# Reordering ScalarE's queue and moving LN1's scale, rows and halves by a slot in a fused graph and expert kernel

## The chip, the cores and the metric

One NeuronCore of a Trainium2 chip runs the whole kernel in one launch. The metric is the device time in microseconds of that launch, the median of several runs. A profiled execution on the chip gives the rows below; its times are microseconds from the start of its span, durations are us unless marked ns. PE is TensorE, PEld its weight loads, DVE is VectorE, ACT is ScalarE, POOL is GpSimd, SP is SyncE.

## The reference

```python
def _layernorm(x, axis=-1, eps=1e-05):
    m = jnp.mean(x, axis=axis, keepdims=True)
    v = jnp.var(x, axis=axis, keepdims=True)
    return (x - m) / jnp.sqrt(v + eps)
...
        # _L0_gnn_ref(A, X, W, b): N = 1024 nodes, S = 25 neighbours
        mask = A != 0
        neg_inf = jnp.float32(-jnp.inf)
        pri = -jnp.arange(N, dtype=jnp.float32)
        scores = jnp.where(mask, pri, neg_inf)
        vals, idx = jax.lax.top_k(scores, S)
        valid = vals > neg_inf
        feats = jax.vmap(lambda x, i: x[i])(X, idx)
        feats = jnp.where(valid[..., None], feats, neg_inf)
        agg = feats.max(axis=2)
        degree = mask.sum(axis=-1)
        agg = jnp.where((degree <= S)[..., None], jnp.maximum(agg, 0.0), agg)
        h = jnp.concatenate([X, agg], axis=-1)
        out = jax.nn.relu(jnp.einsum('bnf,fo->bno', h, W) + b)
...
        # _L0_ffn_ref: 16 experts, hidden 256, the two best per token
        logits = jnp.einsum('bsd,de->bse', x, gate_w) + gate_b
        probs = jax.nn.softmax(logits, axis=-1)
        top_probs, top_idx = jax.lax.top_k(probs, 2)
...
    x = x + _L0_gnn_ref(adj, _layernorm(x, axis=-1), L0_gnn_W, L0_gnn_b)
    x = x + _L0_ffn_ref(_layernorm(x, axis=-1), L0_ffn_gate_w, L0_ffn_gate_b, L0_ffn_w1, L0_ffn_w2, L0_ffn_w3)
```

x is (8, 1024, 128) in float32, adj (8, 1024, 1024) in int32. So for every node the first 25 neighbours in index order are found, the elementwise maximum of their normalised features is taken, a linear layer with relu and a residual gives x1, and x1 passes, normalised again, through the two best of 16 experts.

## The kernel before

**Chunks.** The graph stage runs 16 chunks, two per batch: chunk k = 2b (h = 0) and k = 2b + 1 (h = 1), 512 nodes each. `chunks` (line 276) has the first and the last apart and a loop over b between them. "Odd chunk" below is one with h = 1.

**Slots.** The first 8 neighbours of a node are gathered from memory by GpSimd (`gather`, line 499, 8 indirect DMAs of 128 rows for each of four groups i, 32 per chunk). The other 17 are 17 slots: for slot s a one-hot matrix of "rank equals s + 9" (128 x 4096) selects the neighbour by a matrix product. `slot_product` (line 1120) does 16 matmuls into one of five PSUM banks, and VectorE's `take_max` (line 820) folds the bank into agg.

**Who makes the one-hots.** VectorE makes 11 of 17 with one compare (`make_onehot`, line 810). ScalarE makes slots 1, 4, 7, 10, 13 and 16 in two passes over two halves each: `distances` (line 570, absolute value, line 577), four slots ahead, and `finish_onehot` (line 580, relu, line 585), three ahead. The ring of one-hots has five places, so a piece of slot s waits until TensorE is done with slot s - 5, near the border of two chunks with another one.

**What rides along.** In slots of chunk k the previous chunk is finished (`fin`): its maximum merged (slot 3), the linear layer (5), x1 and LN2's statistics on VectorE (6), LN2's root on ScalarE (`root2`, slot 7), its scale on VectorE (`ln2_scale`, slots 8 or 10), the normalised payload on ScalarE (`apply2`, line 624), the transposes of it on TensorE (`transpose_x2`, line 1158, slot 10 for h = 0 and 13 for h = 1), ScalarE's eviction (`evac_x2`), and the logits on TensorE (slot 12 or 15). The next one is prepared (`prep`): adjacency rows counted and ranked on VectorE, and in odd chunks LN1 of the next batch: statistics (`ln1_stats`, slot 8), root on ScalarE (`root1`, slot 9), scale on VectorE (`ln1_scale`), rows on ScalarE (`apply1`, line 592), the high halves in f16 on ScalarE (`hi_part`, line 603), the low halves on VectorE (`lo_part`, line 805). Slot 0 of the next chunk waits for the low halves (`s_parts`). SyncE stores the rows to `feat`, from which GpSimd gathers.

**What sets the order.** Every engine has one queue, written out by its `slots` function: the constants of lines 46 to 51 say in which slot a step stands. Within a slot the order of the code holds. On VectorE a slot is: one-hot of slot s + 3, the steps above in the order of `slots` (line 981), among them `near_reduce` (line 766) in slots 4, 9, 12 and 15, which waits for the gathers of group i, and last `take_max`. `lo_part` stands behind `near_reduce` in that list, so in the same slot it comes after it. On GpSimd (line 520) a batch is 32 gathers of the even chunk, 16 of the odd one, 16 scatters of the batch before, and the 16 other gathers; it starts on the odd chunk's when VectorE has written `nb_row` in slot 12 of the even chunk (line 761).

Of the kernel before, what the change touches and what calls it, by code (L numbers as in the profile page):

```python
# [19 lines left out]
def build(nc, x, adj, W, bias, gate_w, gate_b, w1, w2, w3, out):  # L20
# [6 lines left out]
    P = 128  # L27
    B, N, C = x.shape
    NE, _, HID = w1.shape
    NB = N // P  # L30
    CH = 512
# [14 lines left out]
    COUNT_AT, FIND_AT, ROWS_AT = (0, 2, 5, 10), (1, 3, 7, 11), 12  # L46
    REDUCED = (4, 9, 12, 15)
    MERGE_AT, GNN_AT = 3, 6
    ROOT2_AT, SCALE2_AT, PAY_AT, X2_AT, LOGIT_AT, LOGITS_AT = 7, (8, 10), (9, 12), (10, 13), (12, 15), (12, 16)
    LN1_AT, ROOT1_AT, SCALE1_AT, XS_AT, HI_AT, LO_AT = 8, 9, 10, 11, 12, 14  # L50
    ROUTE_AT, POSITIONS_AT = 13, 16
    EPS = 1e-5
    SCALE = 4096.0
# [27 lines left out]
    with ctx:  # L81
# [485 lines left out]
        def _(act):  # L567
# [20 lines left out]
            def root1(b):  # L588
                act.wait_ge(s_ln1, LN1 * b + LN1_VAR)
                act.activation(std1[:, 1, :], std1[:, 0, :], ACT.Sqrt).then_inc(s_std1, 1)  # L590

            def apply1(k, b):

                act.wait_ge(s_ln1, LN1 * (b + 1))
                wait(act, s_xt, k - 1)
                wait(act, s_parts, k)
                wait(act, s_feat, 16 * b)
                for t in range(NB):
                    last = act.activation(xs[:, t, :], xin[:, t, :], ACT.Identity, bias=std1[:, 3, t:t + 1],  # L599
                                          scale=std1[:, 2, t:t + 1])  # L600
                last.then_inc(s_xs, 1)

            def hi_part(k, b):
                act.wait_ge(s_xs, b + 1)
                wait(act, s_slot, S * (k - 1))
                act.activation(xparts[:, 0, :, 0, :], xs[:, :, :], ACT.Copy).then_inc(s_hi, 1)

            def second_chunk(k):

                act.wait_ge(s_parts, k)  # L610
                wait(act, s_slot, S * (k - 1))
                act.activation(xparts[:, 1, :, :, :], xparts[:, 0, :, :, :], ACT.Copy)
                wait(act, s_xt, k - 1)
                act.activation(xs_2[:, :, :], xs[:, CT:NB, :], ACT.Copy).then_inc(s_parts, 1)

            def evac_xs(k):
                act.wait_ge(s_xt, k + 1)
                act.activation(xs_t[:, :], fin_ps[:, :], ACT.Copy).then_inc(s_xtev, 1)

            def root2(k):  # L620
                act.wait_ge(s_ln2, LN2 * k + LN2_VAR)
                act.activation(std2[:, 1, :], std2[:, 0, :], ACT.Sqrt).then_inc(s_std2, 1)

            def apply2(k, h):

                act.wait_ge(s_ln2, LN2 * (k + 1))
                act.wait_ge(s_col, k + 1)
                for t in range(CT):
                    last = act.activation(pay[:, :, h, t, 0:C], x1[:, CT * k + t, :].unsqueeze(1).broadcast_to([P, 2, C]),  # L629
                                          ACT.Identity, bias=std2[:, 3, t:t + 1], scale=std2[:, 2, t:t + 1])  # L630
                last.then_inc(s_pay, 1)

            def evac_x2(k):
                act.wait_ge(s_x2t, k + 1)
                act.activation(x2_t[:, :], fin_ps[:, :], ACT.Copy).then_inc(s_x2tev, 1)

            def slots(k, b, h, prep, fin):
                for s in range(S):
                    if fin and s == 1:
                        evac_xs(k - 1)  # L640
                    if fin and s == ROOT2_AT:
                        root2(k - 1)
                    if fin and s == PAY_AT[h]:
                        apply2(k - 1, 1 - h)
                    if fin and s == X2_AT[h]:
                        evac_x2(k - 1)
                    if prep and h and s == ROOT1_AT:
                        root1(b + 1)
                    if prep and h and s == XS_AT:
                        apply1(k + 1, b + 1)  # L650
                    if prep and h and s == HI_AT:
                        hi_part(k + 1, b + 1)
                    if prep and not h and s == HI_AT:
                        second_chunk(k + 1)
                    for step, ahead in ((finish_onehot, s + AHEAD), (distances, s + AHEAD + 1)):
                        if ahead in ACT_SLOTS:
                            step(k, h, ahead)
                        elif prep and ahead - S in ACT_SLOTS:
                            step(k + 1, 1 - h, ahead - S)

            root1(0)
            apply1(0, 0)
# [2 lines left out]
            for s in range(AHEAD + 1):  # L665
                if s in ACT_SLOTS:
                    distances(0, 0, s)
                    if s < AHEAD:
                        finish_onehot(0, 0, s)
            chunks(act, slots)  # L670
            evac_xs(NCHUNK - 1)
            root2(NCHUNK - 1)
# [608 lines left out]
```

## Time and profile before

| what | value |
|---|---|
| median of 3 runs | 1379.12 us (1378.08 to 1379.67) |
| the profiled execution | 1377.88 us, of it span 1376.1 us |
| PE busy | 1237.8 us (90%) |
| DVE busy | 1090.1 us (79%) |
| POOL busy | 1011.7 us (74%) |
| ACT busy | 962.3 us (70%) |
| one half of a pass of ScalarE (lines 577, 585) | 1993 and 1989 ns |
| POOL waits for stored features | 45.1 us, 3 times, the longest 36.6 us |
| store of the features, issue to landing | 6.1 us |
| chain that ended last | PE 60%, DVE 15%, issue 11%, SP's queue 5% |

The span is one number, the busy shares are averages over two stages: the chunks (44 to 1075 us) and the experts behind them. A busy TensorE is not the bound by itself; what a wait costs is read at the place where it stands.

### The profile page before, as it was taken

Reading aid. Unit: us, or ns where it says so; the run is one execution under the profiler, and the core shown is the slowest. Engines: PE = TensorE matmul, PEld = TensorE weight load, DVE = VectorE, ACT = ScalarE, POOL = GpSimd, SP = SyncE. Lnnn points to the kernel's source line nnn. Section 1 sums busy time; section 2 is a strip of 40 time slices with the busy share of each in tenths; the row PEclk is TensorE's granted clock in tenths of the full one; section 3 lists DMA queues with packets and bytes.
Section 4 is the critical chain, followed back from the end, with each engine's and each line's share of the span. In section 5 each row is a group of like instructions: output and inputs, shape, how many; then the busy total and the mean of one; then the engine's idle time right before and its main releaser. Section 6 shows DMA issues by size and latency. Waiting matters only on the chain.

```text
span 1376.1 us, 25536 instructions
## 1 busy us (share of the span) xinstructions
PE 1237.8 (90%) x6928; PEld 713.8 (52%) x6929; DVE 1090.1 (79%) x2069; ACT 962.3 (70%) x1028; POOL 1011.7 (74%) x949
## 2 busy tenths in 40 slices
PE   0899999999989998999899989998999489999960
PEld 0344454445545454445444444444554289999960
DVE  7879898979898988989798979898967555555549
ACT  1886978698778878796879597869877145555530
POOL 1678687887788788878787888788777088877860
PEclk9999999999999999999999999999999789999985
DMA  9634234334243334334342424343371123333339
GB/s 265 156 92 125 73 104 93 101 103 110 74 129 94 90 87 120 86 94 109 96 107 71 124 78 107 81 114 86 81 217 46 32 72 96 94 92 88 92 97 321
DMA packets 178978, 147.92 MB, mean 107 GB/s; under 512 B 85080, under 2 KB 157152, under 8 KB 178912
## 3 DMA queue, kind: packets, MB, share of 16 engines
q1 hardware_dynamic: 145376, 91.56, 24.8%
q0 software_dynamic: 25088, 51.50, 13.7%
q10 hardware_dynamic: 8448, 4.20, 1.0%
q14 instruction: 50, 0.41, 0.1%
q8 instruction: 16, 0.26, 0.1%
HBM read 97.80 MB, written 32.59 MB: 95 GB/s over the span
## 4 chain that ended last, share of the span: by engine, by line
PE 60%; DVE 15%; issue 11%; SPq 5%; ACT 3%; POOL 3%; DMA 2%; DVEq 1%; POOLq 0%; ACTq 0%
PE slot L1131 49%; PE slot L1229 4%; DVE onehot L817 3%; DVE agg L827 2%; SPq L410 2%; POOL pair_rows L558 1%; ACT xs L599 1%; SPq L414 1%; DVE onehot L1109 1%; DVE onehot L1114 1%; ACT pay L629 1%; PE fin_ps L1167 1%; PE fin_ps L1238 1%; SPq L367 1%; PE rk_ps L1238 1%
## 5 line engine op out<-in xcount | busy, mean ns | idle before, releaser
L1131 PE MATMUL slot<-onehot,xparts 128*128 128x512 f16 x4352 | 961.5, 381 | 38.2 <-DVE onehot L817 38.1
L505 POOL DMA_INDIRECT near<-feat,nb_row x512 | 662.9, 1295 | 216.4 <-issue 152.4
L1131 PEld LDWEIGHTS slot<-onehot,xparts 128*128 128x128 f16 x4352 | 427.6, 99 | 539.4 <-issue 49.1
L585 ACT ACTIVATE onehot<-onehot,one 128x2048 f16<-128x2048 f16 x192 | 372.7, 1989 | 0.0
L827 DVE TENSOR_TENSOR agg<-slot,agg 128x512 f32<-128x512 f32 x256 | 174.8, 683 | 99.2 <-PE slot L1131 96.2
L577 ACT ACTIVATE onehot<-rank_t,slot_bias 128x2048 f16<-128x2048 f16 x96 | 186.8, 1993 | 79.8 <-PE slot L1131 79.7
L577 ACT ACTIVATE onehot<-shared,slot_bias 128x2048 f16<-128x2048 f16 x96 | 186.6, 1992 | 66.2 <-PE slot L1131 56.3
L516 POOL DMA_INDIRECT dispatched<-pay,pos_i x128 | 163.5, 1278 | 69.6 <-issue 38.7
L558 POOL DMA_INDIRECT pair_rows<-onehot,pair_i x144 | 145.0, 1007 | 35.3 <-POOL pair_i L549 23.7
L1229 PE MATMUL slot<-onehot,xs 128*128 128x128 f32 x1152 | 156.7, 280 | 2.8 <-DVE xs L1066 2.7
L733 DVE TENSOR_TENSOR_SCAN shared<-shared 128x1024 f16<-128x1024 f16 x64 | 146.7, 2292 | 2.2
L1229 PEld LDWEIGHTS slot<-onehot,xs 128*128 128x128 f32 x1152 | 142.4, 195 | 5.3 <-ACT onehot L683 3.3
L817 DVE TENSOR_SCALAR onehot<-rank_t 128x4096 f16<-128x4096 f16 x88 | 110.1, 1252 | 14.7 <-PE slot L1131 14.7
L1072 DVE TENSOR_TENSOR onehot<-slot,onehot 128x256 f32<-128x256 f32 x144 | 61.1, 425 | 69.7 <-PE fin_ps L1238 34.9
L817 DVE TENSOR_SCALAR onehot<-shared 128x4096 f16<-128x4096 f16 x88 | 109.2, 1242 | 7.6 <-DMA shared<-shared 7.6
L688 ACT ACTIVATE onehot<-slot 128x256 f32<-128x256 f32 x144 | 55.1, 383 | 84.3 <-PE slot L1229 83.7
L1066 DVE COPY xs<-shared 128x512 f32 x144 | 63.4, 441 | 32.3 <-issue 28.0
L743 DVE FIND_INDEX8 found<-wanted,shared 128x8 uint32<-128x1024 f16 x64 | 77.9, 1219 | 0.0
L1215 PE MATMUL slot<-ident,onehot 128*128 128x128 f32 x144 | 40.0, 280 | 15.2 <-DVEq L979 9.4
L683 ACT ACTIVATE onehot<-slot 128x128 f32<-128x128 f32 x144 | 39.2, 273 | 19.8 <-PE slot L1215 19.8
L768 DVE TENSOR_TENSOR halves<-near 128x512 f32<-128x512 f32 x64 | 43.8, 684 | 4.3 <-DMA near<-feat,nb_row 4.2
L726 DVE TENSOR_SCALAR shared<-adj_in 128x1024 f16<-128x1024 int32 x64 | 44.3, 692 | 3.3 <-DMA adj_in<-in_adj 3.3
(142 smaller groups left out, 893.3 us busy)
## 6 DMA issues: line engine op xcount, KB each, us to landing
adj_in<-in_adj SPq DMA_DIRECT2D x64, 512.0 KB, 4.7
onehot<-dispatched SPq DMA_DIRECT2D x144, 64.5 KB, 1.9
near<-feat,nb_row POOLq DMA_INDIRECT x512
shared<-pair_rows SPq DMA_DIRECT2D x16, 512.0 KB, 5.9
xin<-in_x SPq DMA_DIRECT2D x8, 512.0 KB
feat<-fill SPq DMA_DIRECT2D x4, 1024.0 KB
feat<-xs SPq DMA_DIRECT2D x8, 512.0 KB, 6.1
shared<-in_L_ffn_w SPq DMA_DIRECT2D x2, 2048.0 KB
```

The lines of the kernel that those rows point to most:

```text
L505: pool.indirect_dma_start(out=near[:, i, c, :], out_offset=None, in_=feat[:, :], in_offset=bass.IndirectOffsetOnAxis(ap=nb_row[:, h, i, c: ...
L516: pool.indirect_dma_start(out=dispatched[:, :], out_offset=bass.IndirectOffsetOnAxis(ap=pos_i[:, c, t:t + 1].bitcast(u32), axis=0), in_=pa ...
L558: pool.indirect_dma_start(out=pair_rows[:, :], out_offset=bass.IndirectOffsetOnAxis(ap=pair_i[:, u:u + 1].bitcast(u32), axis=0), in_=yd[:, ...
L577: act.activation(onehot[:, ring(h, s), part], rank_t[h][:, part], ACT.Abs, bias=slot_bias[:, s:s + 1]).then_inc(s_dist, 1)
L585: last = act.activation(part, part, ACT.Relu, bias=one[:, 0:1], scale=-1.0)
L733: dve.tensor_tensor_scan(running[:, i, :], member[:, i, :], member[:, i, :], 0.0, ALU.add, ALU.max)\
L743: last = dve.max_index(found[:, i, :], wanted[:, :], member[:, i, :])
L817: dve.tensor_scalar(onehot[:, ring(h, s), :], rank_t[h], float(SG + s + 1), None, ALU.is_equal)\
L827: dve.tensor_tensor(agg[:, h, :], bank[ring(h, s)][:, :], agg[:, h, :], ALU.max).then_inc(s_max, 1)
L1066: dve.tensor_copy(w_tile[:, u % 2, :], w12[:, ds(e, 1), :].rearrange("p a h -> p (a h)"))\
L1131: last = pe.matmul(bank[r][:, :], xparts[:, h, j, part_, :], onehot[:, r, j * CH:(j + 1) * CH], start=(j == 0 and part_ == 0), stop=(j == ...
L1229: last = pe.matmul(bank[2 + u % 2][:, c * P:(c + 1) * P], w_tile[:, u % 2, c * P:(c + 1) * P], xd_t[:, u % 2, :], start=True, stop=True)
```

## The change

Seven steps move by the constants or the order of the code; none is added or removed, and their work is the same. On ScalarE `root2` and `root1` now stand at the end of their slots, behind the one-hot pieces; `apply2` of odd chunks moves from slot 12 to 11, `apply1` from 11 to 12, `hi_part` from 12 to 13. On VectorE `ln1_scale` moves from slot 10 to 11 and `lo_part` from 14 to 15.

```diff
-    ROOT2_AT, SCALE2_AT, PAY_AT, X2_AT, LOGIT_AT, LOGITS_AT = 7, (8, 10), (9, 12), (10, 13), (12, 15), (12, 16)
-    LN1_AT, ROOT1_AT, SCALE1_AT, XS_AT, HI_AT, LO_AT = 8, 9, 10, 11, 12, 14
+    ROOT2_AT, SCALE2_AT, PAY_AT, X2_AT, LOGIT_AT, LOGITS_AT = 7, (8, 10), (9, 11), (10, 13), (12, 15), (12, 16)
+    LN1_AT, ROOT1_AT, SCALE1_AT, XS_AT, HI_AT, LO_AT = 8, 9, 11, 12, (12, 13), 15
...
                 for s in range(S):
                     if fin and s == 1:
                         evac_xs(k - 1)
-                    if fin and s == ROOT2_AT:
-                        root2(k - 1)
                     if fin and s == PAY_AT[h]:
                         apply2(k - 1, 1 - h)
                     if fin and s == X2_AT[h]:
                         evac_x2(k - 1)
-                    if prep and h and s == ROOT1_AT:
-                        root1(b + 1)
                     if prep and h and s == XS_AT:
                         apply1(k + 1, b + 1)
-                    if prep and h and s == HI_AT:
+                    if prep and h and s == HI_AT[1]:
                         hi_part(k + 1, b + 1)
-                    if prep and not h and s == HI_AT:
+                    if prep and not h and s == HI_AT[0]:
                         second_chunk(k + 1)
                     for step, ahead in ((finish_onehot, s + AHEAD), (distances, s + AHEAD + 1)):
...
+                    if fin and s == ROOT2_AT:
+                        root2(k - 1)
+                    if prep and h and s == ROOT1_AT:
+                        root1(b + 1)
```

ScalarE's queue in slots 11 and 12 of an odd chunk, before: L599 are LN1's rows, L629 the payload (four pieces, the first is shown).

```order
L274 REGISTER_ALU
L599 ACTIVATE xs<-xin,std 128x128 x8
L626 REGISTER_ALU
L629 ISA
L629 ACTIVATE pay<-x,std 128x2x128
```

The same place of the change, with the payload's last piece:

```order
L629 ISA
L629 ACTIVATE pay<-x,std 128x2x128
L594 ISA
L274 REGISTER_ALU
L599 ACTIVATE xs<-xin,std 128x128 x8
```

The payload moved ahead of LN1's rows.

VectorE's queue in slots 10 and 11 of an odd chunk, the piece of the difference: L800 and L802 are LN1's scale, L726 and L733 mark and count adjacency rows, L827 is a maximum, L817 a one-hot.

```order
 L861 SCALAR_TENSOR_TENSOR std<-mv,std 128x4
+L726 TENSOR_SCALAR shared<-adj_in 128x1024
+L730 REGISTER_ALU
+L733 SCALAR_TENSOR_TENSOR shared<-shared 128x1024
+L821 REGISTER_ALU
+L827 TENSOR_TENSOR agg<-slot,agg 128x512
+L817 TENSOR_SCALAR onehot<-rank_t 128x4096
 L800 RECIPROCAL std<-std 128x8
 L801 REGISTER_ALU
 L802 SCALAR_TENSOR_TENSOR std<-mv,std 128x8
```

LN1's scale moved behind a count, a maximum and a one-hot.

VectorE's queue in slots 14 and 15 of an odd chunk, of the change: L768 to L775 reduce the gathered rows, L807 makes the low halves.

```order
L817 TENSOR_SCALAR onehot<-shared 128x4096
L821 REGISTER_ALU
L827 TENSOR_TENSOR agg<-slot,agg 128x512
L768 TENSOR_TENSOR halves<-near 128x512
L769 ISA
L770 TENSOR_TENSOR halves<-halves 128x256
L771 REGISTER_ALU
L775 SCALAR_TENSOR_TENSOR near_max<-halves,floor 128x128
L807 TENSOR_TENSOR xparts<-xs,xparts 128x8x128
```

Before, L807 stood right behind the first of these rows, ahead of L768.

## Rows read from the trace of the kernel before

**Rows 1.** List of waits, whole span: who for whom, total us, times, longest.
```profile
PE fin_ps L1161 <- ACT pay L629: 29.1, 9, 6.0
POOL near L505 <- DVE nb_row L761: 18.3, 7, 3.1
DVE halves L768 <- DMA near<-feat,nb_row: 4.2, 3, 1.5
```

**Rows 2.** Timeline of TensorE: start, duration, line, count, [idle before and its end].
```profile
148.18 0.66 PE L1161 MATMUL fin_ps<-ident,pay 128*128 128x128 f32 x4 [0.76 <-ACT pay L629]
246.31 27.79 PE L1131 MATMUL slot<-onehot,xparts 128*128 128x512 f16 x128
277.68 0.66 PE L1161 MATMUL fin_ps<-ident,pay 128*128 128x128 f32 x4 [3.58 <-ACT pay L629]
...
1059.18 0.66 PE L1161 MATMUL fin_ps<-ident,pay 128*128 128x128 f32 x4 [0.66 <-ACT pay L629]
...
1085.08 1.12 PE L1161 MATMUL fin_ps<-ident,pay 128*128 128x128 f32 x4 [6.01 <-ACT pay L629]
```

**Rows 3.** Chain that ended last: start, us, what; chunks 9 and 13.
```profile
669.25 1.11 PE fin_ps L1161 x4
...
680.34 10.37 PE slot L1131 x48
...
932.59 0.66 PE fin_ps L1161 x4
...
940.95 10.37 PE slot L1131 x48
```

**Rows 4.** Windows: stretch, length, PE busy (count), granted clock, DMA share, GB/s.
```profile
279.00:282.00 3.00, 3.00 (x8) 0.50 1.04 343
...
539.00:543.00 4.00, 3.13 (x17) 1.00 0.91 228
```

**Rows 5.** Timeline of ScalarE in chunk 3.
```profile
257.77 0.21 ACT L622 ACTIVATE std<-std 128x4 f32<-128x4 f32 x1 [3.90 <-DVE std L852]
...
264.69 0.21 ACT L590 ACTIVATE std<-std 128x8 f32<-128x8 f32 x1 [2.92 <-DVE std L795]
...
268.71 3.88 ACT L585 ACTIVATE onehot<-onehot,one 128x2048 f16<-128x2048 f16 x2
272.49 3.17 ACT L599 ACTIVATE xs<-xin,std 128x128 f32<-128x128 f32 x8
275.57 2.06 ACT L629 ACTIVATE pay<-x,std 128x256 f32 x4
277.53 1.04 ACT L606 ACTIVATE xparts<-xs 128x1024 f16<-128x1024 f32 x1
```

**Rows 6.** Timeline of VectorE in chunk 3.
```profile
268.72 0.16 DVE L861 SCALAR_TENSOR_TENSOR std<-mv,std 128x4 f32<-128x4 f32 x1
...
272.63 1.30 DVE L817 TENSOR_SCALAR onehot<-rank_t 128x4096 f16<-128x4096 f16 x1
...
285.25 1.22 DVE L807 TENSOR_TENSOR xparts<-xs,xparts 128x1024 f16<-128x1024 f32 x1
```

**Rows 7.** Timeline of VectorE in slot 15 of chunk 13.
```profile
942.33 0.72 DVE L768 TENSOR_TENSOR halves<-near 128x512 f32<-128x512 f32 x1 [1.45 <-DMA near<-feat,nb_row]
...
943.54 0.36 DVE L775 SCALAR_TENSOR_TENSOR near_max<-halves,floor 128x128 f32<-128x128 f32 x1
```

**Rows 8.** Timeline of GpSimd, and line 505: durations in ns, least, median, most.
```profile
211.59 1.00 POOL L505 DMA_INDIRECT near<-feat,nb_row  x1 [3.12 <-DVE nb_row L761]
...
338.70 0.94 POOL L505 DMA_INDIRECT near<-feat,nb_row  x1 [0.30 <-issue]
342.77 1.01 POOL L505 DMA_INDIRECT near<-feat,nb_row  x1 [3.13 <-DVE nb_row L761]
...
603.27 1.01 POOL L505 DMA_INDIRECT near<-feat,nb_row  x1 [1.35 <-DVE nb_row L761]
...
L505 POOL DMA_INDIRECT near<-feat,nb_row x512: 940/985/2665, 42.1 to 1064.7; - x171
```

## The prediction, made before the run

> **What bounds the kernel now.** Read the list of waits first, then the places. From 44 to 1075 us TensorE runs 16 chunks of 17 slots, and it is the engine with almost no gaps there. The largest wait that is TensorE's own is for line 629, ScalarE's payload: 29.1 us in nine places [rows 1]. Two of them are the last chunk (0.66 us) and the tail behind the loop (6.01 us) [rows 2]. The other seven stand in the odd chunks 1, 3, ... 13, ahead of the transposes of x2 in slot 13: 0.76 us in chunk 1 and 3.46 to 3.81 us in the six others, which leaves 29.1 - 6.0 - 0.7 - 0.8 = 21.6 us for these six. Even chunks have no such wait.
>
> Second, what follows such a wait. From the transposes to slot 15 the chain takes 8.36 us in chunk 13 and 11.09 us in chunk 9 [rows 3]: the granted clock fell to 0.50 (1.2 GHz) behind the wait in chunks 3, 5, 9 and 11, and stayed at 1.00 in chunks 7 and 13 [rows 4]. By the same pairs of chain rows the four lost 1.7, 1.45, 2.7 and 1.4 us, 7.2 us in all. So 0.8 + 21.6 + 7.2 = 29.6 us could go at most.
>
> Third, the engine behind it. ScalarE in chunk 3 [rows 5]: after the square root of LN2 it runs second passes and first passes back to back, but it waits for VectorE's variance at 264.69, so slot 13's pieces end only at 272.5; then come LN1's rows (3.17 us) and only then the payload, ready at 277.6. TensorE stood from 274.1.
>
> Fourth, GpSimd, which no total makes conspicuous. It issues 64 gathers and 16 scatters per batch. From 211.59 to the end of the row at 338.70 it works without a wait, 128.05 us, then waits 3.13 us for nb_row and starts the next round at 342.77 [rows 8]. Such a wait occurs seven times, 18.3 us in all [rows 1]. A batch takes 131.1 us where it waits 3.1 us. Whoever shortens a batch by more than 2.8 us (3.13 less the 0.30 us that it always has between issues) meets this engine.
>
> **The change part by part**, in chunk 3, on the clock of the trace of before.
> Square root of LN2 behind slot 10's second pass: that pass needs no root and starts at 253.9, when the first pass ends, so it fills the 3.90 us idle ahead of 257.77 [rows 5]. The root keeps its time, since VectorE's variance sets it. Cost nothing.
> Slot 13's first pass ahead of LN1's root: it needs slot 8, which TensorE ends at 260.2 (slots 5 to 12 run from 246.3, 3.46 us each [rows 2]). It runs 260.2 to 264.1 in what was idle; the root stays at 264.69; the second pass runs 264.9 to 268.7. Gain 3.8 us on ScalarE.
> Payload ahead of LN1's rows, one slot earlier: its scale is ready at 268.9 [rows 6], so it runs 268.9 to 271.0, 6.6 us earlier than 277.6 and 3.1 us ahead of TensorE's 274.1. The wait of 3.58 us goes, and a cover of 3.1 us stands in its place.
> LN1's scale one slot later: it stood right behind LN2's and now stands behind a count, a maximum and the one-hot that ends at 273.9 [rows 6]. These start 0.4 us earlier without it, and it takes 0.4 us: about 274.0. ScalarE idles 271.0 to 274.0. LN1's rows end at 277.1 instead of 275.6, so features reach memory 1.5 us later. At the first batch change GpSimd waits for them anyway (8.5 us in two waits, beside the 36.6 us at the start), and it then waits longer, which the 3.12 us at 211.59 take up. In the later chunks the gathers of the next batch start at 286.5, 9 us after the rows are done, and the store takes 6.1 us to land: nothing.
> What is late next on ScalarE: slot 16's first pass 277.1 to 281.0, x2's eviction to 281.5, the feature halves (1.04 us) to 282.5, slot 16's second pass to 286.3, the next chunk's slot 1 to 294.0. TensorE without the wait: slots 13 and 14 to 281.4, logits to 282.3, slot 15 to 285.8. It then waits 0.5 us for slot 16 and about 0.2 us later. So 0.7 us a chunk comes back as a wait for ScalarE. By TensorE and ScalarE alone the seven chunks give 29.6 - 6 x 0.7 = 25 us.
> Low halves one slot later: line 807 moves from slot 14, ahead of VectorE's wait for a gather, to slot 15, behind it. The next chunk's slot 0 needs it. In chunk 13 VectorE waits 1.45 us for the gather and starts at 942.33; the three halvings end at 943.90 [rows 7], the subtraction (1.22 us [rows 6]) would end at 945.1, and slot 0 can start at 945.2. Before it started at 940.95 + 6.91 = 947.9 [rows 3]. So this gather lets the chunk end 2.7 us earlier at most, plus what GpSimd itself comes forward. This is the new wait: **LO behind near**.
>
> **The sum.** GpSimd comes forward by 0.8 us in chunk 1 and then by each wait less 0.30: 3.13, 3.12, 1.35, 3.12 and 3.12 us at 342.77, 473.87, 603.27, 735.38 and 866.49 [rows 8], 12.3 us, 13.1 us in all when chunk 13's gathers run. TensorE by its own path would be 25 us early there. The gather decides: 13.1 + 2.7 = 15.8 us. (Chunk by chunk: after chunk 3 4.8 early by TensorE's path, after 5 9.5, after 7 the gather holds it to 9, after 9 13.3, after 11 16, after 13 15.8.) Chunks 14 and 15 have no LN1 and no such subtraction, and the last one's payload waits for VectorE's scale, which comes late for the tile map's sake, as before: 0. Everything behind the loop moves with it. One thing is open: in chunk 13 TensorE then stands about 3.3 us at slot 0, and behind waits of 3.46 to 3.81 us the clock fell in four of six cases, at 1.4 us or more; I take half of one, 0.8 us. 15.0 us.
> The profiled execution took 1377.9 us (span 1376.1) and the median of three is 1379.1; 15.0 off the median gives **1364 us**.
>
> **A rule against the change.** Gathers of one kind take 0.94 us at best and up to 2.67 us [rows 8]; the long ones come where VectorE makes its one-hots. The Trainium skill, page "SBUF — State Buffer", section "SBUF: two separate sides", says that VectorE in a two-port mode keeps GpSimd from writing its descriptors. By that rule a shorter batch packs the same VectorE work into less time around the same gathers. As a mechanism of this kernel it is the third rival below.
>
> **The rivals.**
> 1. GpSimd does not decide: gathers get quicker, or the batch is bound by TensorE and ScalarE. For it: total waits are small everywhere. Against: VectorE already waits for gathers in three places [rows 1], and 128.05 us of issue are work. It gives 25 us: 1354. Chance 0.08.
> 2. The payload comes early but half of it is given back: ScalarE's later chain costs 2 us a chunk instead of 0.7, or the clock falls at each new wait. As the gathers hold TensorE anyway up to 3 us a batch, only the rest counts: 9 to 12 us, 1367 to 1370. Chance 0.12.
> 3. GpSimd's round grows, through the contention named above. Rounds of before took 128.0 to 129.0 us (start at 603.27: 129.0, by the waits ahead of 735.38). One more microsecond in five rounds costs 5: 1369. For it: the one odd round is the one that started with the least idle time. Chance 0.12.
> 4. Slower: the same mechanism, further. The subtraction behind the gather makes slot 0 wait where it did not. It costs time on balance only if chunk 13's last gather lands 2.7 us later than now though everything else is earlier, that is, if a round takes over 131.1 us instead of 128.05. At 132 us it gives +5: 1384. Nothing shows a round over 129. Chance 0.03.
> 5. The payload does not get earlier, since its scale waits for GpSimd's leave to overwrite the last payload (line 857), which comes with the scatters. By the trace this wait never held VectorE; forward by 16 us while GpSimd comes by 13, its slack shrinks by 3. It would cover at most the last chunks: 0 to 3 us of gain lost, within the range. As a complete failure, 1379: chance 0.05.
> My forecast has 0.60, with 1360 to 1368 as its own range.
>
> **How the numbers follow.** The range 1354 to 1370 takes in the forecast, rivals 1 to 3 and the bounds of the open terms. A change of 0.2%, 2.8 us, is about what this kernel's measurement can tell. Faster: forecast and rivals 1, 2, 3, 0.92. Same: rival 5, 0.05. Slower: rival 4, 0.03.
>
> **What would show it.** In the profile of after: TensorE's waits for line 629 in the loop gone, 6.7 us left of 29.1. GpSimd's waits for nb_row gone from the third round on. VectorE's wait for gathers (line 768) grows from 4.2 us to some 30 us, and TensorE waits for line 807 at slot 0 of chunks 8 to 14, 1 to 3.5 us each. ScalarE's second pass of slot 16 ends 0.5 us after TensorE wants it. The batch takes 128 us. I am wrong if batches take 126.5 us (rival 1), if GpSimd's rounds are over 128.5 us (3), or if TensorE still waits for line 629.

## The result, and the profile after

| | before | after |
|---|---|---|
| median, four runs each | 1379.39 us (1378.08 to 1380.89) | 1354.01 us (1353.85 to 1356.40) |
| ratio, with its 95% interval | | 0.983 (0.981 to 0.985) |
| profiled execution | 1377.88 us, span 1376.1 | 1353.85 us, span 1352.1 |

The change takes 25.4 us off by the medians and 24.0 us by the two spans. The forecast was 1364 us, 15 us off. So the sign and the place were right and the size was 10 us short; the measured time lies 0.01 us inside the lower end of the range.

Start again with the list of waits. Three rows answer to [rows 1], three are new: line 635 is ScalarE's eviction of x2, line 585 its second pass, line 807 the low halves.

The list of waits of the changed kernel, whole span (who for whom: total us, times, longest):

```profile
DVE halves L768 <- DMA near<-feat,nb_row: 25.9, 7, 4.4
...
PE fin_ps L1161 <- ACT pay L629: 6.7, 2, 6.0
PE fin_ps L1167 <- ACT xs_t L635: 2.8, 7, 0.7
...
POOL near L505 <- DVE nb_row L761: 3.1, 1, 3.1
...
PE slot L1131 <- ACT onehot L585: 2.1, 7, 0.4
PE slot L1131 <- DVE xparts L807: 2.1, 5, 0.5
```

Of TensorE's 29.1 us for the payload 6.7 are left, the last chunk's and the tail's. GpSimd waits for `nb_row` once instead of seven times. VectorE now waits 25.9 us for gathers where it waited 4.2: GpSimd used to wait, and is now waited for. The profile says the same in its line on the chain that ended last (shares of the span by engine):

```profile
span 1352.1 us, 25536 instructions
...
PE 53%; POOL 19%; issue 10%; DVE 9%; DMA 3%; SPq 2%; ACT 2%; POOLq 0%; DVEq 0%; ACTq 0%
```

GpSimd has 19% of this chain; in the chain of before it had 3%. Its busy share is 74% in both kernels, so that number shows nothing of it.

ScalarE in chunk 3, against [rows 5] (start, duration, line, count, idle before and its end):

```profile
257.00 0.20 ACT L622 ACTIVATE std<-std 128x4 f32<-128x4 f32 x1 [0.34 <-DVE std L852]
259.34 3.90 ACT L577 ACTIVATE onehot<-rank_t,slot_bias 128x2048 f16<-128x2048 f16 x2 [2.13 <-PE slot L1131]
263.95 0.21 ACT L590 ACTIVATE std<-std 128x8 f32<-128x8 f32 x1 [0.71 <-DVE std L795]
264.07 3.88 ACT L585 ACTIVATE onehot<-onehot,one 128x2048 f16<-128x2048 f16 x2
268.26 2.08 ACT L629 ACTIVATE pay<-x,std 128x256 f32 x4 [0.31 <-DVE std L861]
273.27 3.19 ACT L599 ACTIVATE xs<-xin,std 128x128 f32<-128x128 f32 x8 [2.94 <-DVE std L802]
...
281.57 3.88 ACT L585 ACTIVATE onehot<-onehot,one 128x2048 f16<-128x2048 f16 x2
```

The idle times ahead of the two roots shrank from 3.90 and 2.92 us to 0.34 and 0.71: slot 13's pieces fill them. The payload runs at 268.3 instead of 275.6.

TensorE in the same chunk, against [rows 2]:

```profile
272.96 0.60 PE L1161 MATMUL fin_ps<-ident,pay 128*128 128x128 f32 x4
273.39 7.07 PE L1131 MATMUL slot<-onehot,xparts 128*128 128x512 f16 x32
280.78 1.06 PE L1167 MATMUL fin_ps<-gw,xs_t 128*128 128x16 f32 x8 [0.32 <-ACT xs_t L635]
281.69 3.61 PE L1131 MATMUL slot<-onehot,xparts 128*128 128x512 f16 x16
285.59 6.64 PE L1131 MATMUL slot<-onehot,xparts 128*128 128x512 f16 x30 [0.28 <-ACT onehot L585]
```

The transposes start without a wait, the 32 matmuls behind them take 7.07 us, and two short waits for ScalarE stand where one long one was.

What sets the end is read at the end of chunk 13. First the chain that ended last (start, us, what):

```profile
918.24 1.31 issue
920.80 2.48 DMA near<-feat,nb_row
924.80 1.22 DVE xparts L807
926.24 3.62 PE slot L1131 x16
```

Then VectorE there, against [rows 7]:

```profile
923.30 0.72 DVE L768 TENSOR_TENSOR halves<-near 128x512 f32<-128x512 f32 x1 [4.27 <-DMA near<-feat,nb_row]
...
924.52 0.36 DVE L775 SCALAR_TENSOR_TENSOR near_max<-halves,floor 128x128 f32<-128x128 f32 x1
924.80 1.21 DVE L807 TENSOR_TENSOR xparts<-xs,xparts 128x1024 f16<-128x1024 f32 x1
```

A gather lands, VectorE reduces it, then subtracts the halves, then slot 0 starts. VectorE waited 4.27 us for it where it had waited 1.45. Slot 0 of chunk 14 starts at 926.2 instead of 947.9, 21.7 us earlier.

GpSimd's rounds, last. The windows of before from the first gather behind the wait to its end (stretch, length, POOL busy (count), granted clock, DMA share, GB/s), where [rows 8] gave the length only:

```profile
342.70:470.75 128.05, 103.90 (x80) 0.99 0.36 97
735.35:863.36 128.01, 103.90 (x80) 0.99 0.35 95
```

and of after:

```profile
337.75:464.82 127.07, 102.95 (x80) 1.00 0.38 101
592.50:719.68 127.18, 103.08 (x80) 1.00 0.39 100
```

The same 80 instructions take 1.0 us less. The next round of after starts at once, with the usual 0.30 us:

```profile
337.78 0.94 POOL L505 DMA_INDIRECT near<-feat,nb_row  x1 [0.30 <-issue]
...
465.15 0.94 POOL L505 DMA_INDIRECT near<-feat,nb_row  x1 [0.30 <-issue]
```

So a round takes 127.37 us from start to start. Six start with the odd chunk's gathers: 210.60, 337.78, 465.15, 592.53, 720.01 and 847.36 in after, and 211.59, 342.77, 473.87, 603.27, 735.38 and 866.49 in before. GpSimd is 1.0 us forward at the first and 19.1 us at the last.

### The profile page after: what moved, and what is told of

It is laid out like the page before. It is cut to its first block, busy times and chain, and to the rows that moved or that the text cites. A ratio compares the mean times of both kernels' runs of the same rounds, so it can differ in the third digit from the quotient of the medians.

```text
span 1352.1 us, 25536 instructions
## 1 busy us (share of the span) xinstructions
PE 1231.6 (91%) x6928; PEld 708.4 (52%) x6929; DVE 1090.6 (81%) x2069; ACT 961.3 (71%) x1028; POOL 1006.7 (74%) x949
## 3 DMA queue, kind: packets, MB, share of 16 engines
q1 hardware_dynamic: 145376, 91.56, 25.4%
## 4 chain that ended last, share of the span: by engine, by line
PE 53%; POOL 19%; issue 10%; DVE 9%; DMA 3%; SPq 2%; ACT 2%; POOLq 0%; DVEq 0%; ACTq 0%
PE slot L1131 40%; POOL near L505 9%; POOL dispatched L516 8%; PE slot L1229 6%; POOL pair_rows L558 2%; DVE onehot L817 1%; PE rk_ps L1238 1%; PE fin_ps L1238 1%; DVE onehot L1109 1%; DVE onehot L1114 1%; POOL pair_i L549 1%; SPq L367 1%; DMA near<-feat,nb_row 1%; PE slot L1215 1%; PE fin_ps L1153 1%
## 5 line engine op out<-in xcount | busy, mean ns | idle before, releaser
L1131 PE MATMUL slot<-onehot,xparts 128*128 128x512 f16 x4352 | 957.2, 380 | 42.3 <-DVE onehot L817 38.1
L1131 PEld LDWEIGHTS slot<-onehot,xparts 128*128 128x128 f16 x4352 | 424.8, 98 | 541.7 <-issue 50.2
L827 DVE TENSOR_TENSOR agg<-slot,agg 128x512 f32<-128x512 f32 x256 | 174.3, 681 | 55.9 <-PE slot L1131 51.9
L733 DVE TENSOR_TENSOR_SCAN shared<-shared 128x1024 f16<-128x1024 f16 x64 | 146.7, 2292 | 2.2
L817 DVE TENSOR_SCALAR onehot<-rank_t 128x4096 f16<-128x4096 f16 x88 | 111.1, 1263 | 14.5 <-PE slot L1131 14.5
L817 DVE TENSOR_SCALAR onehot<-shared 128x4096 f16<-128x4096 f16 x88 | 111.0, 1262 | 7.6 <-DMA shared<-shared 7.6
L768 DVE TENSOR_TENSOR halves<-near 128x512 f32<-128x512 f32 x64 | 43.8, 685 | 25.9 <-DMA near<-feat,nb_row 25.9
L629 ACT ACTIVATE pay<-x,std 128x256 f32 (+1 forms) x64 | 33.2, 591 | 26.9 <-DVE std L861 26.2
L683 ACT ACTIVATE onehot<-slot 128x128 f32<-128x128 f32 x144 | 39.1, 272 | 18.3 <-PE slot L1215 18.2
```

The lines of the kernel that those rows point to most:

```text
L733: dve.tensor_tensor_scan(running[:, i, :], member[:, i, :], member[:, i, :], 0.0, ALU.add, ALU.max)\
L817: dve.tensor_scalar(onehot[:, ring(h, s), :], rank_t[h], float(SG + s + 1), None, ALU.is_equal)\
L827: dve.tensor_tensor(agg[:, h, :], bank[ring(h, s)][:, :], agg[:, h, :], ALU.max).then_inc(s_max, 1)
L1131: last = pe.matmul(bank[r][:, :], xparts[:, h, j, part_, :], onehot[:, r, j * CH:(j + 1) * CH], start=(j == 0 and part_ == 0), stop=(j == ...
```

## The experiments

Eleven kernels ran, in three groups, each group on one chip beside the kernel before: roots_only to low_halves_14 (before: 1377.84 us), gathers_more_before to one_port_op (1377.93), after_again to reduce_later (1378.34). "A round" below is the time from the first scatter of one batch to that of the next on GpSimd; in after the third to fifth are 127.36, 127.49 and 127.36 us.

| kernel | us, median (lowest to highest) | ratio to before, 95% |
|---|---|---|
| roots_only | 1354.35 (1352.86 to 1354.80) | 0.982 (0.9804 to 0.9837) |
| payload_only | 1357.62 (1356.90 to 1359.06) | 0.9846 (0.9829 to 0.9862) |
| ln1_later_only | 1354.97 (1354.29 to 1358.66) | 0.9837 (0.982 to 0.9854) |
| low_halves_14 | 1355.13 (1353.88 to 1356.66) | 0.9832 (0.9816 to 0.9849) |
| gathers_more_before | 1378.16 (1373.18 to 1381.23) | 0.9996 (0.9979 to 1.0013) |
| gathers_more_after | 1372.57 (1369.73 to 1376.71) | 0.9966 (0.995 to 0.9982) |
| two_port_op | 1358.00 (1356.84 to 1359.77) | 0.9854 (0.983 to 0.9879) |
| one_port_op | 1354.30 (1353.71 to 1356.42) | 0.9827 (0.9802 to 0.9852) |
| after_again | 1357.22 (1356.12 to 1359.25) | 0.9851 (0.9831 to 0.9871) |
| rows_early | 1352.28 (1351.66 to 1355.25) | 0.9821 (0.9804 to 0.9838) |
| reduce_later | 1355.08 (1354.51 to 1355.77) | 0.9835 (0.982 to 0.985) |

### One part of the change at a time

**The roots alone**, the kernel before with this edit:

```diff
-                    if fin and s == ROOT2_AT:
-                        root2(k - 1)
...
-                    if prep and h and s == ROOT1_AT:
-                        root1(b + 1)
...
                     for step, ahead in ((finish_onehot, s + AHEAD), (distances, s + AHEAD + 1)):
...
+                    if fin and s == ROOT2_AT:
+                        root2(k - 1)
+                    if prep and h and s == ROOT1_AT:
+                        root1(b + 1)
```

> The change's two root moves alone: the slots of payload, LN1's scale, rows, high and low halves are those of before. Theory G (after the change GpSimd's queue of gathers sets the length of a batch, and the low halves behind the last gather pass this on to TensorE): LN1's rows run 269.3 to 272.4 and the payload is done at 274.4 in chunk 3, so TensorE's wait for it shrinks from 3.6 to 0.3 us and the clock doesn't fall; the low halves stand ahead of the gather, so TensorE is not held by it at slot 0, and the loop gains as much as the change or up to 6 us more: 1348 to 1354 us, 1349 the likeliest. Theory A (the payload's place ahead of the rows is what pays): TensorE still waits 1 us or more a chunk, 1357 to 1365 us.

Measured 1354.35 us, just above the 1348 to 1354 that were expected and 5 us above the likeliest value. ScalarE in chunk 3 of this kernel:

```profile
264.17 3.88 ACT L585 ACTIVATE onehot<-onehot,one 128x2048 f16<-128x2048 f16 x2
268.65 3.18 ACT L599 ACTIVATE xs<-xin,std 128x128 f32<-128x128 f32 x8 [0.60 <-DVE std L802]
271.74 2.06 ACT L629 ACTIVATE pay<-x,std 128x256 f32 x4
```

LN1's rows still stand ahead of the payload, but both come 3.8 us earlier, and the payload ends at 273.8 instead of 277.6. TensorE's waits for it are down to 12.3 us, 6.0 of them in the tail. VectorE's wait for gathers is 32.5 us in 13 places, and GpSimd's rounds behind the first are 126.4 to 128.4 us: GpSimd decides here too, and what the low halves ahead of the gather were to add did not come.

**The payload alone**, the kernel before with this edit:

```diff
-    ROOT2_AT, SCALE2_AT, PAY_AT, X2_AT, LOGIT_AT, LOGITS_AT = 7, (8, 10), (9, 12), (10, 13), (12, 15), (12, 16)
+    ROOT2_AT, SCALE2_AT, PAY_AT, X2_AT, LOGIT_AT, LOGITS_AT = 7, (8, 10), (9, 11), (10, 13), (12, 15), (12, 16)
```

> The payload alone in slot 11 of odd chunks, ahead of LN1's rows; the roots stay ahead of the one-hot pieces. Theory G: slot 13's second pass ends at 272.5, the payload at 274.5, so 0.4 us are left of TensorE's wait; the rows then end at 277.7, slot 16's first pass at 282.6, x2's eviction at 283.2, and TensorE waits 1.3 us for it at the logits: 1.7 us a chunk come back, 29.6 less 10 us, about 1359 us. Theory A: all of the gain is here, 1354 us.

Measured 1357.62 us. TensorE still waits 4.9 us for the payload in the loop and the last chunk, and 5.9 us for x2's eviction (line 635) where after has 2.8. The expectation added these waits up and came within 2 us. But GpSimd waits only once for `nb_row` here too, and its second round took 129.1 us.

**LN1's steps alone**, the kernel before with this edit (in its code `apply2` stands ahead of `apply1`, so in slot 12 the payload comes first):

```diff
-    LN1_AT, ROOT1_AT, SCALE1_AT, XS_AT, HI_AT, LO_AT = 8, 9, 10, 11, 12, 14
+    LN1_AT, ROOT1_AT, SCALE1_AT, XS_AT, HI_AT, LO_AT = 8, 9, 11, 12, (12, 13), 15
```

> LN1's scale, rows, high and low halves one slot later alone; with that the payload in slot 12 stands ahead of the rows too, by the order of the code. Theory G: payload done at 274.5 as with the payload alone, then waits for x2's eviction (0.3), slot 16 (0.5) and slot 1 (0.3): 1.5 us a chunk; about 1359 us. Rival: a delay alone can only cost or do nothing: 1379 us or more.

Measured 1354.97 us, 4 us better than expected. Its first five rounds take 127.2 to 127.4 us, the first one too, which takes 129.3 in after.

The three parts alone give 23.5, 20.2 and 22.9 us, 66.6 in sum, and all together 25.4. Each removes most of the same wait, and what any of them can give ends where GpSimd stops waiting. That is the pattern of one cap, not of three gains. GpSimd's own queue shows the cap. Its last batch of odd-chunk gathers starts at 974.7 us in after, 974.1 in ln1_later_only, 977.0 in roots_only and 979.3 in payload_only, which is also the slowest of the four.

### The new wait behind the gather

**The subtraction back in slot 14**, the changed kernel with this edit:

```diff
-    LN1_AT, ROOT1_AT, SCALE1_AT, XS_AT, HI_AT, LO_AT = 8, 9, 11, 12, (12, 13), 15
+    LN1_AT, ROOT1_AT, SCALE1_AT, XS_AT, HI_AT, LO_AT = 8, 9, 11, 12, (12, 13), 14
```

> The change with the low halves back in slot 14, ahead of VectorE's wait for the last gather. Theory G: TensorE's waits for line 807 at slot 0 (0.4 us in each of five chunks) go, VectorE's waits for gathers stay at 20 us or more, and GpSimd's rounds stay at 127.4 us since it never waits: 0 to 3 us faster than the change, 1352 us. Rival (the gathers don't hold anything, ScalarE's later chain does): 1354 us, and VectorE's idle time elsewhere.

TensorE in the same place of chunk 13 of this kernel:

```profile
917.06 3.61 PE L1131 MATMUL slot<-onehot,xparts 128*128 128x512 f16 x16
920.95 7.08 PE L1131 MATMUL slot<-onehot,xparts 128*128 128x512 f16 x32 [0.28 <-ACT onehot L585]
```

Slot 16 and slot 0 run in one piece, the wait for line 807 is gone. But the time is 1355.13 us, not the expected 1352: VectorE's next steps still wait 27.9 us for gathers, and chunk 14's linear layer starts 1.6 us earlier than in after (942.8 against 944.4). In the profiled executions the loop ends 1.4 us earlier and the stage behind it, whose code is the same, takes 1.8 us longer. So the wait on line 807 costs at most about 1.5 us here. That GpSimd's rate reaches TensorE elsewhere once this wait is gone is argued, not shown.

### Is it GpSimd? The same work added to both kernels

Two gathers more in every batch, into a buffer that nobody reads:

```diff
+            def more(b, h):
+                wait(pool, s_more, 32 * b)
+                pool.nop(nofuse=True)
+                for c in range(2):
+                    pool.indirect_dma_start(
+                        out=extra[:, c, :], out_offset=None, in_=feat[:, :],
+                        in_offset=bass.IndirectOffsetOnAxis(ap=nb_row[:, h, 3, c:c + 1].bitcast(u32), axis=0))\
+                        .then_inc(s_more, 16)
...
                         gather(k, h, i)
+                    more(b, h)
                     gather(k + 1, 1, 0)
```

On the kernel before:

> The kernel before with two more gathers per batch on GpSimd (into a buffer that nobody reads), ahead of its wait for nb_row in slot 12 of even chunks: 2 x (0.94 + 0.30) us, up to 3.5 us where VectorE stretches them. Theory G: in the kernel before GpSimd waits 3.1 us there in five of seven batches and 1.35 us in two, so most of it is hidden: 0 to +4 us, 1380 us. Rival (gathers cost nothing or everything the same way in both kernels): the same difference as in the changed kernel.

On the changed kernel:

> The changed kernel with the same two gathers more per batch. Theory G: GpSimd never waits from the third batch on, so each batch gets longer by all of it, 2.5 to 3 us in 6 batches: +14 to +18 us, 1368 to 1372 us, rounds of 130 us, and the low halves' wait at slot 0 grows to some 3 us. Rival (TensorE or ScalarE's later chain sets the batch): 0 to +5 us.

Before goes from 1377.93 to 1378.16 us: nothing. After goes from 1354.0 (or 1357.2, by after_again) to 1372.6: 15 to 19 us, and 18 against one_port_op, which ran beside it and is as fast as after. Its rounds are 129.6 to 132.0 us, some 3 us longer than in after, and TensorE pays for them where the prediction put the new wait (line 807 has the number 819 here, L1131 is L1143, L768 is L780). The list of waits of the changed kernel with the gathers:

```profile
DVE halves L780 <- DMA near<-feat,nb_row: 44.3, 13, 4.9
...
PE slot L1143 <- DVE xparts L819: 16.1, 6, 3.3
```

TensorE's timeline there:

```profile
551.59 3.62 PE L1143 MATMUL slot<-onehot,xparts 128*128 128x512 f16 x16 [3.08 <-DVE xparts L819]
```

In before the same 2.5 us of issue (two rows of 0.94 us and two gaps of 0.30) fall into GpSimd's wait for `nb_row`, which vanishes from its list; its odd-chunk gathers start 131.0 to 131.5 us apart, where before has mostly 131.1, and VectorE waits 18.2 us for gathers instead of 4.2. So the old kernel had room for two gathers and hardly for a third. This pair is the one that tells the theories apart: if TensorE and ScalarE alone decided (rival 1), after would have had room for it as well.

### How a gather comes to take longer

The contention rival said that VectorE's compares keep GpSimd's gathers waiting. Two operations of about the same length were added to VectorE in slot 15 of odd chunks of the changed kernel, right ahead of its wait for the gather.

```diff
+                    if prep and h and s == REDUCED[3]:
+                        dve.tensor_scalar(shared[:, 1, :], rank_t[h], 9.0, None, ALU.is_equal)
```

> The changed kernel with one more f16 compare of 128x4096 on VectorE (1.22 us, like a one-hot, its result not read) in slot 15 of odd chunks, where VectorE stands idle for 3.4 to 4.4 us ahead of the last gather. Theory L (VectorE's compares stretch the gather issues that they meet, 0.94 to 1.55 us in the trace, and GpSimd's round is the batch): rounds grow by 0.6 us or more, +3 to +8 us: 1357 to 1362 us. Rival (what is done in VectorE's idle time is free): 1354 us.

```diff
+                    if prep and h and s == REDUCED[3]:
+                        dve.tensor_reduce(extra[:, :], xin[:, :, :], AX.X, ALU.max)
```

> The control of the run before: a tensor_reduce over 128x1024 f32 (about 1.1 us, its result not read) in the same place instead of the compare. Theory L: reduces of this kind don't stretch the gather issues, 1354 us (0 to +1). Rival (any work of VectorE there slows GpSimd or the chain): as much as with the compare.

VectorE's timeline with the compare:

```profile
537.41 1.34 DVE L1010 TENSOR_SCALAR shared<-rank_t 128x4096 f16<-128x4096 f16 x1
542.39 0.70 DVE L768 TENSOR_TENSOR halves<-near 128x512 f32<-128x512 f32 x1 [3.63 <-DMA near<-feat,nb_row]
```

GpSimd's timeline with the compare:

```profile
536.15 1.55 POOL L505 DMA_INDIRECT near<-feat,nb_row  x1 [0.30 <-issue]
538.01 1.55 POOL L505 DMA_INDIRECT near<-feat,nb_row  x1 [0.30 <-issue]
539.87 0.94 POOL L505 DMA_INDIRECT near<-feat,nb_row  x1 [0.30 <-issue]
```

GpSimd's timeline with the reduction (lines one higher):

```profile
535.17 1.56 POOL L506 DMA_INDIRECT near<-feat,nb_row  x1 [0.30 <-issue]
537.03 0.94 POOL L506 DMA_INDIRECT near<-feat,nb_row  x1 [0.30 <-issue]
538.28 0.94 POOL L506 DMA_INDIRECT near<-feat,nb_row  x1 [0.30 <-issue]
```

One gather takes 1.55 us in either kernel; it meets the one-hot of line 817 just ahead. The second is 1.55 us only where the new compare runs. From the second round on the rounds are 0.35 to 0.64 us longer with the compare than in after (127.79, 127.72, 128.02, 127.71, 126.38) and at most 0.07 us longer with the reduction (the first round, 129.33 in after, varies by itself). The totals on the same chip are 1358.0 and 1354.3 us, with no run of the one in the range of the other. The rounds make some 2.5 us of these 3.7; the rest is not accounted for. Both operations lie in VectorE's wait, so VectorE's own queue does not account for it.

This is the rule of the Trainium skill, page "SBUF — State Buffer", section "SBUF: two separate sides", that GpSimd cannot write the descriptors of its DMAs while VectorE runs an operation in a two-port mode. The trace agrees if the added compare runs in such a mode, which no row names: 0.94 us became 1.55. The compare and the reduction also differ in how much they write, and no run separates the two.

### The changed kernel again, and two variants

> The changed kernel again, as the measure for the two others on one chip: 1354 us, GpSimd's rounds of 127.4 us.

The same code gave 1357.22 us here, and in its profiled execution one round took 129.64 us. The windows of GpSimd (stretch, length, POOL busy (count), granted clock, DMA share, GB/s), that round and the next:

```profile
490.20:619.80 129.60, 105.26 (x80) 0.99 0.38 100
619.90:747.20 127.30, 102.96 (x80) 1.00 0.39 101
```

The same 80 instructions took 2.3 us more. TensorE at slot 0 then waited (timeline):

```profile
545.69 5.31 PE L1131 MATMUL slot<-onehot,xparts 128*128 128x512 f16 x16 [2.23 <-DVE xparts L807]
```

The windows of TensorE behind it (stretch, length, PE busy (count), granted clock, DMA share, GB/s):

```profile
546.80:550.20 3.40, 3.40 (x10) 0.50 0.17 39
551.00:556.00 5.00, 5.00 (x27) 1.00 0.30 72
```

The granted clock was 0.50 (1.2 GHz), and the 16 matmuls take 5.31 us instead of 3.62. Everything behind is 3.2 us later than in the first profile of after. Of that GpSimd was already 1.7 us late before the clock fell: the same gather starts at 541.51 here and at 539.83 there. By the next round it is 3.35 us late (595.88 against 592.53). The fall costs the 16 matmuls 1.7 us, as much as GpSimd lost behind it; that the one follows from the other is not shown. The two medians of this code, 1354.01 and 1357.22 us, are as far apart; whether the other runs had such a round too can't be seen without their traces. Rival 3 had named 128.5 us as the length from which it decides, and two rounds here pass it.

**LN1's steps back to their old slots**, roots and payload as in the change:

```diff
-    LN1_AT, ROOT1_AT, SCALE1_AT, XS_AT, HI_AT, LO_AT = 8, 9, 11, 12, (12, 13), 15
+    LN1_AT, ROOT1_AT, SCALE1_AT, XS_AT, HI_AT, LO_AT = 8, 9, 10, 11, (12, 12), 14
```

> The changed kernel with LN1's scale, rows, high and low halves in their slots of before (10, 11, 12 and 14); the payload stays ahead of the rows and the roots behind the one-hot pieces. This takes away TensorE's waits for ScalarE's later chain (0.3 to 0.7 us a chunk at the logits and slot 16) and for the low halves. Theory G (GpSimd's rounds are the batch): they have nothing to give, so the time stays within 3 us, 1351 to 1355 us. Rival (TensorE and ScalarE set the batch): 1 us a batch, 1347 us.

Measured 1352.28 us, the best median of all. On this chip no run of it is as slow as the fastest of after_again, 4.9 us by the medians; the intervals against before overlap (0.9804 to 0.9838 and 0.9831 to 0.9871). Against the first measurement of after, ratio 0.983, the lead is 0.0009 or 1.2 us. So it beats the change by 1 to 5 us, with the lower figure the safer. The wait for line 807 is gone from its list and the one for x2's eviction is down to 0.7 us; TensorE waits 10.9 us for the payload again, where after has 6.7, and VectorE 29.9 us for gathers. So the waits that TensorE has left do not order these kernels.

**VectorE reduces the gathers later**, on top of it:

```diff
-    REDUCED = (4, 9, 12, 15)
+    REDUCED = (4, 9, 13, 16)
```

> As rows_early, and in all chunks the third and fourth reduction of gathered rows one slot later (13 and 16 instead of 12 and 15). Theory G: GpSimd's rounds stay at 127.4 us, but TensorE may run further ahead of them, since slot 0 and slot 2 of the next chunk no longer stand behind the last gather: up to 6 us come once, 1347 to 1352 us, and not more, as the last gather of the loop ends at 1044 us as before. Rival: the same 1354 us, the place of the reduction doesn't matter.

A miss: 1355.08 us where 1347 to 1352 was expected. The wait that it aimed at was halved, and another took its place (list of waits):

```profile
DVE halves L768 <- DMA near<-feat,nb_row: 15.3, 9, 2.9
...
PE fin_ps L1153 <- DVE agg L781: 7.1, 7, 1.2
```

The wait for the gathers is not the cost, it is GpSimd's rate showing. Later reductions move where it shows, here to TensorE's linear layer, which waits for the merged maximum. The rate itself was not the expected one either: GpSimd's odd-chunk gathers start 128.7 us apart twice, 2.7 us more together than at the same places of rows_early, and the medians are 2.8 us apart. Why these two were longer is open.

## Why the prediction was right, and where it was not

**Right: the payload.** Forecast 268.9 to 271.0, measured 268.3 to 270.3; LN1's rows forecast at 274.0 behind an idle ScalarE, measured 273.3 behind 2.94 us; the rest of line 629's waits forecast at 6.7 us, measured 6.7. The 3.8 us that the prediction gave to LN1's root came as well: in roots_only the payload is 3.8 us earlier by the roots alone, and the kernel is as fast as after.

**Right: what comes back on ScalarE.** Forecast 0.7 us a chunk as a wait for ScalarE. Measured 2.8 us for line 635 and 2.1 us for line 585 in seven chunks, 0.7 a chunk. The sum is right and its parts are not: 0.5 us was forecast for slot 16 and 0.2 later, and no wait for the eviction at the logits. Slot 16's second pass ends at 285.5, forecast 286.3.

**Right: GpSimd becomes the bound**, and with it the terms 12.3 us (the waits of before less 0.30) and 2.7 us. The chain at the end of chunk 13 is the forecast one, and gathers_more_before and gathers_more_after show it by one edit that costs 0 and 15 to 19 us. Rival 1, whose number 1354 came out, is wrong where it says that GpSimd does not decide. But it had two halves, and "gathers get quicker" is in part what happened, as the next step shows; its sign, batches of 126.5 us, did not come, they took 127.4.

**Wrong, without effect: the first batch change.** GpSimd was to wait longer there for the stored features than the 8.5 us of before. It waited 7.4 us, and came 1.0 us forward at the first round where 0.8 was forecast.

**Wrong: the length of a round.** The step "GpSimd comes forward by 0.8 us in chunk 1 and then by each wait less 0.30" took the rounds as fixed. Of its 13.1 us the runs show 19.1:

| term of the sum | forecast | measured |
|---|---|---|
| forward at the first round | 0.8 | 1.0 |
| five waits less 0.30 | 12.3 | 12.3 |
| five rounds shorter | 0 | 5.8 |
| slot 0 of chunk 14 beyond that | 2.7 | 2.6 |
| a clock fall at slot 0 | -0.8 | 0 |
| the stage behind the loop | 0 | 2.5 |
| sum | 15.0 | 24.2, by the spans 24.0 |

The 0.2 us between the sum and the spans lie in chunks 14 and 15, and the medians (25.4 us) hold 1.4 us more than the two profiled executions show.

The five rounds: their lengths in before without the wait, issue gap included, are 128.35, 128.28, 128.35, 129.29 and 128.29 us; in after the starts are 127.18, 127.37, 127.38, 127.48 and 127.35 apart. The differences add to 5.8.

Where that microsecond a round sits can be worked out from the timeline of the 80 rows of one round. At 0.94 us each they would take 75.2 us; they take 103.9 in before and 102.95 in after. Some 35 rows over 1.1 us make nearly all of the difference, 28.0 us in the round at 342.7 of before and 26.8 in the one at 337.7 of after. Of it 14.1 us (before) and 13.5 (after) fall on 12 or 13 rows that overlap a scan of VectorE (line 733), 12.2 and 12.0 on 18 that overlap a one-hot compare and no scan, and 1.8 and 1.3 on the few that overlap neither. So each part shrank a little, the scans' most. The longest are the scans' too: all rows over 2 us in the chunks, 44 in before and 32 in after, start while a scan runs, where the prediction had put the long ones down to the one-hots. The contention of rival 3 is real and large, a good fifth of the round, but in this execution it went down and not up. I had argued that a shorter batch packs the same VectorE work around the same gathers. The number of meetings is set by how many compares and scans there are, and that did not change; how long each lasts depends on where in the gather VectorE starts, and GpSimd that never stops for `nb_row` may meet them at other places. That the phase is the reason is argued, not shown: no run shifted VectorE against GpSimd and changed nothing else. Three kernels limit it. In after_again one round of the same code took 2.3 us more; in payload_only, where GpSimd does not stop either, the 80 rows take up to 104.7 us; and in gathers_more_before it never stops and still takes 29.0 to 29.4 us a round more than 0.94 us a row, where before has 28.7 to 29.7. So how much of the 5.8 us belongs to the change is open.

**Wrong by the same step: the wait at slot 0.** I forecast waits of 1 to 3.5 us for line 807 and half a clock fall. Measured 2.1 us in five places, the longest 0.5, and no fall in the loop, since the gathers came a microsecond a batch earlier. The risk was there: gathers_more_after shows the waits of 3 us, after_again a fall behind 2.23 us.

**Not forecast: the stage behind the loop.** From the last logits (1088.8 and 1067.3) to the end of the span it takes 287.3 us in before and 284.8 in after, with no change in its code. In the profiles of after_again, roots_only, payload_only, ln1_later_only, low_halves_14, rows_early and reduce_later it takes 284.9 to 286.7. So part of the 2.5 us is spread between executions; the cause of the rest is open.

**The range** had 1354 as its lower bound from TensorE's own path, 25 us. It held by 0.01 us, and that is luck: the bound stands for a kernel in which GpSimd does not decide. It has nothing to do with the 5.8 us of shorter rounds and the 2.5 us behind the loop that brought the time down to it. The shortest of the five rounds of before is 128.28 us, so its rows could not have given the 127.4 either.

## What to carry to other kernels

Where removing a wait makes another engine the bound, size the gain by that engine's own cycle, and ask whether the cycle is a constant: here 80 instructions of 0.94 us took 1.3 on average, the long ones where they meet work of VectorE, and a round's length moved by 1 us between the two schedules and by 2 us between two rounds of one execution.

Several small moves that each take the same wait away do not add: 23.5, 20.2 and 22.9 us alone, 25.4 together. To find which engine holds the cap, add the same small work to that engine in the old and the new kernel. The one that has room pays nothing. Keep the added work smaller than the room: here two gathers just filled it.

A descriptor-issuing engine that shows 74% busy can be full: its busy rows and the 0.30 us between them make 127.0 of 127.4 us a round.

## What the runs showed of the hardware that was not expected

One compare of 1.34 us on VectorE lengthened one gather by 0.61 us, a round by 0.35 to 0.64 us, and the changed kernel by 3.7 us by the medians (seven such compares); a reduction of 1.20 us in the same place cost nothing.

TensorE's clock fell to 0.50 behind a wait of 2.23 us (1.2 GHz for 3.4 us, in after_again), and stayed at 1.00 behind one of 3.08 us in gathers_more_after. In that kernel two waits of the same length, 3.27 us, came out differently: the 16 matmuls behind them take 5.31 us once and 3.62 the other time (TensorE's timeline):

```profile
419.81 5.31 PE L1143 MATMUL slot<-onehot,xparts 128*128 128x512 f16 x16 [3.27 <-DVE xparts L819]
...
811.48 3.62 PE L1143 MATMUL slot<-onehot,xparts 128*128 128x512 f16 x16 [3.27 <-DVE xparts L819]
```

The window behind the wait of 3.08 us (stretch, length, PE busy (count), granted clock, DMA share, GB/s):

```profile
551.60:555.20 3.60, 3.60 (x18) 1.00 0.17 47
```

The length of the wait alone does not tell which of the two comes. Of the five waits of 2.9 to 3.3 us at this place in gathers_more_after one brought a fall, so the half that the prediction took was high, and the 0.8 us with it small beside the rest.

The same 80 instructions of GpSimd took 103.0 us in one round and 105.3 in another of the same execution, by the windows of after_again.
